# Earlier start of the score maxima and re-placed ring work in an attention kernel

**Profiler page.** One profiled execution on the slowest core, in us unless ns is written; L12 is line 12 of the kernel. 1 busy time (PEld: TensorE's weight loads), 2 busy tenths in 40 slices (PEclk: granted clock), 3 DMA queues, 4 the chain that ended last, 5 costly groups with the idle time before them and its releaser, 6 DMA issues.

```text
span 251.3 us, 10075 instructions
## 1 busy us (share of the span) xinstructions
PE 235.5 (94%) x4278; PEld 122.3 (49%) x4278; DVE 216.0 (86%) x590; ACT 186.6 (74%) x368; POOL 105.0 (42%) x169
## 2 busy tenths in 40 slices
PE   6789688989999999999999999999999999999963
PEld 6347254234445445554554455545545555564432
DVE  6799478999999999999998999899999989994172
ACT  2166803178989997889879888998887899899921
POOL 5558909736638575483323043105300530170120
PEclk9799979999999999999999999999999999999999
DMA  6725667200102722360045003501740120011503
GB/s 185 243 83 167 198 188 205 63 3 8 67 23 88 208 92 106 112 174 4 4 130 151 4 3 129 154 3 42 226 99 4 52 81 4 4 46 44 164 10 86
DMA packets 15878, 22.96 MB, mean 91 GB/s; under 512 B 1988, under 2 KB 10564, under 8 KB 15832
## 3 DMA queue, kind: packets, MB, share of 16 engines
q1 hardware_dynamic: 15764, 22.29, 29.2%
q10 hardware_dynamic: 68, 0.02, 0.0%
HBM read 13.70 MB, written 8.39 MB: 88 GB/s over the span
## 4 chain that ended last, share of the span: by engine, by line
PE 75%; DVE 13%; ACT 4%; DMA 4%; issue 2%; POOL 1%; SPq 0%; DVEq 0%
PE psA L969 24%; PE psB L969 23%; PE psV L1041 22%; DVE prod L851 6%; PE psB L957 2%; DMA rest<-o_scratch 2%; PE psB L924 1%; PE psA L1083 1%; DVE rest L864 1%; DVE prod L813 1%; DMA x_sb<-x 1%; DMA o_scratch<-ot 1%; ACT ring L732 1%; DVE stats L777 1%; DVE rot L820 1%
## 5 line engine op out<-in xcount | busy, mean ns | idle before, releaser
L851 DVE CUSTOM_DVE_ANT_0 prod<-psA,cmask 128x128 f32<-128x128 f32 (+7 forms) x256 | 178.1, 754 | 14.8 <-PE psA L969 13.7
L732 ACT ACTIVATE ring<-psB 128x512 f32<-128x512 f32 x288 | 153.7, 604 | 22.0 <-PE psB L969 19.0
L969 PE MATMUL psB<-qs,ks 128*32 128x512 bf16 (+3 forms) x1536 | 99.1, 327 | 0.1
L969 PE MATMUL psA<-ks,qs 128*32 128x512 bf16 (+3 forms) x1536 | 93.4, 329 | 2.8 <-DVE mx L851 2.5
L1041 PE MATMUL psV<-ring,va 128*32 128x512 f32 (+3 forms) x768 | 76.7, 487 | 0.3 <-POOL ring L576 0.3
L969 PEld LDWEIGHTS psB<-qs,ks 128*32 128x32 bf16 x1536 | 41.3, 96 | 47.3 <-ACT ring L732 21.7
L576 POOL TENSOR_SCALAR_AFFINE_SELECT ring<-ring 128x512 f32<-128x512 f32 x64 | 39.5, 637 | 42.9 <-ACT ring L732 42.7
L969 PEld LDWEIGHTS psA<-ks,qs 128*32 128x32 bf16 x1536 | 34.1, 96 | 37.6 <-DVE mx L851 20.2
L556 POOL CAST shifts<-mx 128x16 bf16<-128x16 f32 x16 | 3.2, 198 | 67.3 <-DVE mx L851 67.3
L1041 PEld LDWEIGHTS psV<-ring,va 128*32 128x32 f32 x768 | 22.2, 110 | 16.1 <-issue 7.7
L851 DVE DVE_READ_ACCUMULATOR2_ANT mx<- 128x1 f32 x256 | 21.4, 83 | 0.0
(11 more groups left out here) (95 smaller groups left out, 158.6 us busy)
## 6 DMA issues: line engine op xcount, KB each, us to landing
qs<-q_scratch SPq DMA_DIRECT2D x16, 288.0 KB
ks<-k_scratch SPq DMA_DIRECT2D x16, 288.0 KB
o_scratch<-ot SPq DMA_DIRECT2D x12, 256.0 KB, 2.2
q_scratch<-ot SPq DMA_DIRECT2D x20, 128.0 KB, 2.7
k_scratch<-ot SPq DMA_DIRECT2D x12, 128.0 KB, 2.1
x_sb<-x SPq DMA_DIRECT2D x4, 256.0 KB, 4.2
rope_sb<-rope SPq DMA_DIRECT2D x2, 512.0 KB, 6.6
rot<-o_scratch SPq DMA_DIRECT2D x3, 256.0 KB, 4.4
```

Source lines behind the costliest of these rows:

```text
L732: act.activation(ring[:, s % P_RING, k * HALF:(k + 1) * HALF], bank_b(e % B_RING), ACT.Exp)\
L851: last = dve.tensor_tensor_reduce(masked_scores[:, u % 2, at:at + w], psA[:, (u % 2) * SEQ + at:(u % 2) * SEQ + at + w], cmask[:, SEQ - w: ...
L969: mm = pe.matmul(psum[strip:strip + STRIP, at:at + size], keys[:, strip:strip + STRIP], queries, start=True, stop=True)
```

**Starting point.**

- profiled execution's own time / its span: 252.98 us / 251.3 us
- runs: 252.98, 250.8, 249.23 us
- TensorE busy: 235.5 us (94%)
- VectorE busy: 216.0 us (86%)
- ScalarE busy: 186.6 us (74%)
- GpSimd busy: 105.0 us (42%)
- chain that ended last: PE 75%, DVE 13%, ACT 4%, DMA 4%
- TensorE clock by 40 slices, tenths: 9799979999... (then 9 throughout)
- TensorE busy by slice, tenths: 6789688989999999999999999999999999999963

**Reference program.**

```python
xn = _layernorm(x)
Q, K, V = (split_heads(xn @ w.T) for w in (wq, wk, wv))
Q, K = _rope(Q, THETA), _rope(K, THETA)
scores = jnp.einsum('bhqd,bhkd->bhqk', Q, K) / sqrt(8)
scores = jnp.where(causal_mask, -jnp.inf, scores)
out = jnp.einsum('bhqk,bhkd->bhqd', softmax(scores), V)
x = x + out.reshape(B, N, D) @ wo.T + (xn @ CB.T) * (SCB / 127.0) + bias
```

**Change tried.** The last unit but one of round 0's maxima moves from ahead of the ring to the third bank of the ring. Most entries of the placement tables of all rounds move by a few banks (rows 0 to 2 of one table are shown; TURN_BANK, VALUE_BANK and SAVE_BANK change likewise, for instance 42 to 43, 7 to 8 and 24 to 25 in their first rows; a bank number in a unit row counts from the round before, so 38 in the first row is bank 2 of round 0). The fourth projection task and the transposes of the last four row tiles move behind the first units. One store of the third chunk is issued ahead of the first stack load. Four more transposes of the identity stand at the program's start.

```diff
@@ -69,48 +69,48 @@
 AHEAD = None
 UNIT_BANK = [
-    [AHEAD, AHEAD, AHEAD, AHEAD, AHEAD, AHEAD, AHEAD, AHEAD, AHEAD, AHEAD, AHEAD, AHEAD, AHEAD, AHEAD, AHEAD, AHEAD, AHEAD, AHEAD, AHEAD, AHEAD, AHEAD, 38],
-    [4, 5, 7, 8, 9, 9, 12, 14, 15, 16, 18, 19, 21, 23, 25, 27, 28, 29, 30, 31, 32, 35],
-    [0, 2, 4, 5, 7, 9, 10, 12, 14, 16, 17, 18, 18, 20, 22, 23, 25, 26, 27, 28, 30, 31],
...
+    [AHEAD, AHEAD, AHEAD, AHEAD, AHEAD, AHEAD, AHEAD, AHEAD, AHEAD, AHEAD, AHEAD, AHEAD, AHEAD, AHEAD, AHEAD, AHEAD, AHEAD, AHEAD, AHEAD, AHEAD, 38, 38],
+    [5, 7, 8, 9, 9, 10, 12, 14, 16, 17, 19, 21, 22, 24, 26, 28, 29, 30, 31, 32, 33, 35],
+    [0, 2, 4, 5, 7, 9, 10, 12, 14, 15, 16, 17, 17, 18, 20, 22, 25, 26, 27, 28, 29, 31],
...
-SPLIT_BANK = [[-3, 2], [-25, -5], [-17, -6], [-8, -8], [-25, -25], [-21, -21], [-12, -12], [-31, -6]]
-LATE_SPLIT = [[-2, 10, 27], [-2, 19, 28], [-2, 29, 50], [19, 59, 59]]
-LATE_BANK = [[6, 30], [9, 30], [32, 54], [55, 62]]
+SPLIT_BANK = [[-3, 4], [-20, -3], [-27, -4], [-18, -18], [-18, -18], [-19, -19], [-21, -21], [-18, -4]]
+LATE_SPLIT = [[-2, -1, 32], [-2, 18, 32], [-2, 23, 37], [20, 44, 59]]
+LATE_BANK = [[1, 8], [8, 30], [28, 31], [34, 52]]
...
 
 HALVES = [(0, 0), (0, 1), (1, ORDER[QUADS - 1][0])]
 LAST_HALF = ORDER[QUADS - 1][1]
-PROJECT_BANK = [261, 271, 290]
+PROJECT_BANK = [261, 271, 292]
 TURN_FIRST = 285
 GROUPS = 2
 TURNED = QUAD * (DH + 1)
 
 
 TASKS = [("v", 0), ("ffn", 0), ("late", 4), ("late", 5), ("v", 1), ("ffn", 1), ("max", 0), ("late", 6), ("late", 7)]
-FIRST_TASKS = 4
-
-TURN_AFTER = 1
+FIRST_TASKS = 3
+
+TURN_AFTER = 2
 ROWS3_FIRST = 4
-TASK_AFTER = {(4, 0): 4, (4, 1): 5, (5, 0): 6, (5, 1): 8, (6, 0): 9, (7, 0): 12, (7, 1): 14, (8, 0): 16, (8, 1): 18}
+TASK_AFTER = {(3, 0): 0, (3, 1): 1, (4, 0): 3, (4, 1): 4, (5, 0): 5, (5, 1): 7, (6, 0): 9, (7, 0): 11, (7, 1): 13, (8, 0): 15, (8, 1): 17}
 LATE = 4
 
 
@@ -421,9 +421,10 @@
                     .then_inc(o_loaded[h], 16)
 
             store_parts(0)
+            store_part(2, 0)
             sp.wait_ge(pads0_ready, 2)
             load_stack(0, 0)
-            for n, c in ((0, 2), (1, 2), (0, 3), (2, 2), (1, 3), (2, 3)):
+            for n, c in ((1, 2), (0, 3), (2, 2), (1, 3), (2, 3)):
                 store_part(c, n)
             load_stack(0, 1)
             sp.wait_ge(pads1_ready, 2)
@@ -925,7 +926,7 @@
                                    start=True, stop=True)
                     mm.then_inc(projected, 1)
 
-            for n in range(22):
+            for n in range(26):
                 pe.transpose(bank_a(3)[:, 0:P], ident[:, :], ident[:, :])
             turn_rows(0)
             pe.wait_ge(wq_scaled, 1)
```

More of the change, by code:

```diff
@@ L71 @@
 UNIT_BANK = [
-    [AHEAD, AHEAD, AHEAD, AHEAD, AHEAD, AHEAD, AHEAD, AHEAD, AHEAD, AHEAD, AHEAD, AHEAD, AHEAD, AHEAD, AHEAD, AHEAD, AHEAD, AHEAD, AHEAD, AHEAD, AHEAD, 38],
[7 rows of a table removed]
+    [AHEAD, AHEAD, AHEAD, AHEAD, AHEAD, AHEAD, AHEAD, AHEAD, AHEAD, AHEAD, AHEAD, AHEAD, AHEAD, AHEAD, AHEAD, AHEAD, AHEAD, AHEAD, AHEAD, AHEAD, 38, 38],
[7 rows of a table added]
 ]
 TURN_BANK = [
[L82 to L89, removed]
+    [AHEAD, 43],
+    [31, 40],
+    [27, 38],
+    [28, 38],
+    [23, 36],
+    [12, 38],
+    [29, 39],
+    [25, 39],
 ]
 VALUE_BANK = [
[8 rows of a table removed]
[8 rows of a table added]
 ]
 SAVE_BANK = [
[L102 to L109, removed]
-]
-SPLIT_BANK = [[-3, 2], [-25, -5], [-17, -6], [-8, -8], [-25, -25], [-21, -21], [-12, -12], [-31, -6]]
-LATE_SPLIT = [[-2, 10, 27], [-2, 19, 28], [-2, 29, 50], [19, 59, 59]]
-LATE_BANK = [[6, 30], [9, 30], [32, 54], [55, 62]]
+    [25, 49],
+    [23, 45],
+    [18, 46],
+    [19, 45],
+    [19, 49],
+    [22, 48],
+    [22, 43],
+    [18, 48],
+]
+SPLIT_BANK = [[-3, 4], [-20, -3], [-27, -4], [-18, -18], [-18, -18], [-19, -19], [-21, -21], [-18, -4]]
+LATE_SPLIT = [[-2, -1, 32], [-2, 18, 32], [-2, 23, 37], [20, 44, 59]]
+LATE_BANK = [[1, 8], [8, 30], [28, 31], [34, 52]]
 def place(i, bank):
```

**After the run.** New time over old: 1.0096, so slower.

The changed kernel takes 252.69 us (median of 16 runs, 250.72 to 254.19); the kernel before took 249.63 us in as many runs beside it (249.04 to 252.98). The ratio is 1.0096, 95% interval 1.0067 to 1.0125: about 1% slower, where 1% faster was forecast. (The ratio is taken from undisturbed runs and is not the quotient of the two medians, which is 1.0123.)

A forecast was written before the change was run, and what follows sets the result against it. TensorE was taken as gapless from about 60 us, with VectorE's round 0 maxima the chain before that. Gains of 2.0 (earlier start), 0.5 (moved unit) and 0.3 (clock) sum to 2.8 us, giving 248.0 us, range 245.2 to 250.6.

The forecast's parts named there:

- the first score unit 2.3 us earlier, of which about 2 us should stay: Ahead of the ring: unit placed before the fourth task starts about 26.4 us instead of 28.66; about 2 us should stay.
- A little later, behind the extra store: Ahead of the ring: the stack load is issued later, so the unit starts about 26.4 us, with TensorE free at 25.4.
- Its work there is only reordered, so the end moves by as much as the ring gets going earlier: From about 60 us: TensorE has no gap, busy all 30.00 us of a stretch, so an earlier ring carries to the end.
- the moved entries counted as nothing: Placement tables: the moved entries were given no term in the sum.
- The moved unit, 0.5 us net: Round 0: the 1.14 us unit no longer delays the first banks, but nearly full VectorE must still do it; 0.5 us net.
- The clock, 0.3 us: TensorE's clock drops near 9 and 33 us: more warm-up and a denser start may spare one; 0.3 counted from 0.9 us.
- The strongest way to slower: Ring: re-placed entries make TensorE wait about 1 us in each of eight rounds, ending at 256 us; slower given 0.02.

**Why the prediction was wrong.**

Forecast was 248.0 us, 2.8 us faster than the 250.8 us known then; measured was 252.69 against 249.63 us. The main cause of the slower time is two losses. The new prologue, in which the first score unit waits for a stack load with other work standing behind it, made round 1 start 1.2 us later in spite of the moved unit, where the forecast had it 2.5 us earlier (2.0 for the start, 0.5 for the moved unit). The new table entries made rounds 1 to 7 of the ring 1.3 us longer, where the forecast had nothing. These are read from one profile before and one after, both without a clock drop. Their spans differ by 3.1 us; the last 0.6 us lies behind the start of the last exponential (11.1 to 11.7 us). The same work took 12.2 us in another profile of the kernel before, so that part isn't put down to the change. Executions without a drop of the clock differ by about 2 us (251.21 against 249.1 to 249.4); most of the rest between the two medians is clock drops. Of its group the profiled execution of the changed kernel is the longest (251.85 us), and that of the kernel before (248.79 us) lies below its median, so the two losses read from them are rather too large than too small.

- **The step that failed most: the first score unit 2.3 us earlier, of which about 2 us should stay.** The 2.3 us was taken from a trace whose clock had dropped: there the unit started at 28.66 us, without a drop at 27.07. The changed kernel's unit started at 26.46, so the gain was 0.6 us. The forecast start of 26.4 us was met by luck: it was put together from TensorE free at 25.4 us and a 1.0 us wait, and measured were 24.1 us and a wait of 2.34 us for the stack load. Then nothing stayed. VectorE was idle 3.6 us between its first maximum and the first exponential, against 1.7 us before. With the new prologue and the old tables that stretch took 23.87 us against 21.65, and round 1 began 1.3 us later than before.
- **"A little later, behind the extra store".** The size of the delay was about right (1.16 us against 1.0), but not what it does. The new order puts the fourth projection task and the last transposes behind the unit that waits, so the transposes started at 30.70 instead of 28.84 us. With the store put back behind the load, the transposes started at 29.55 us, round 1 began at 74.01 us, level with before, and the kernel took 250.65 us. With the old task order and the early store, the first exponential was at 49.28 us, as before. So the early store costs nothing in the old order and 1.15 us in the new one.
- **"Its work there is only reordered, so the end moves by as much as the ring gets going earlier", with the moved entries counted as nothing.** The argument was that TensorE is busy for all of a 30 us stretch. In rounds 1 to 7 it was busy 161.98 of 162.00 us before and 163.20 of 163.30 after, for the same matmuls: full busy time did not mean that no time could be lost. The old kernel with most of the new entries that act in rounds 1 to 7, and nothing else changed, took 251.91 us (ratio 1.0078), those rounds 164.28 us against 161.96; the changed kernel with the old tables back had them at 161.96 again. That the entries cost is shown. The loss arises in rounds 1 to 3 (72.06 to 73.56 us), where the weight loads' waits for exponentials rose from 6.2 to 10.0 us; over all seven rounds they were 18.7 and 18.8 us with the old tables and 22.1 to 22.4 us with the new ones. That these waits carry the loss is likely but not shown, and which of the entries cost was not tried.
- The page "Perfetto Trace Analysis" of the Trainium skill, in the section Identifying the Most-Contended Engine, says that matmul busy share is not a good measure of how close TensorE is to roofline, and names MFU (the share of peak arithmetic) and the busy share of weight loads instead. This trace agrees on the first: by busy matmuls both kernels stand at 100%, while weight loads were busy 83.94 of 162.00 us (52%) before and 83.12 of 163.30 us (51%) after. That share hardly tells the two kernels apart here; the waits of the weight loads do.
- **The moved unit, 0.5 us net.** Counted from the first maximum, the new entries of round 0, this unit among them, brought the first exponential 1.13 us forward in the new prologue (23.87 to 22.74 us), and round 0 gave back 0.70 us of it. That leaves 0.4 us, near the forecast. In the old prologue the same entries brought nothing forward (21.64 against 21.65 us) and made round 0 0.3 us longer (25.02 against 24.70). The unit was never moved alone.
- **The clock, 0.3 us.** The two drops were those of one execution: the kernel before spans 247.1 us without them and 251.3 us with them, of which 3.1 us had been lost by the first exponential. The median of 250.8 us that the forecast started from held the execution with the drops among its three; 249.63 us would have been nearer. The change spared no drop: 32 of 49 executions of the changed kernel had a mean granted clock of 0.989 to 0.993.
- The strongest way to slower was named rightly, re-placed entries that make TensorE wait in the ring, but priced at 1 us in each round, where 1.3 us over seven rounds was measured, and the other loss, ahead of the ring, was not named.

**What to carry to other kernels.**

When an engine that executes in order is given a new instruction ahead of old ones, ask what that instruction waits for and what stands behind it: here a unit that started 0.6 us earlier made the transposes behind it 1.86 us later, because it waited for a load, and VectorE, though it started earlier, then stood idle 1.9 us more. A full busy row of TensorE is no proof that the order of its work is free; compare the length of the stretch and the waits of its weight loads, and give moved entries a term of their own in the sum. Take the starting point of a sum from a profile whose granted clock is that of the typical run.

**What the runs showed of the hardware.**

- A drop of TensorE's granted clock from 2.4 to 1.2 GHz came in one execution and not in another of the same program. Between 6.3 and 12.6 us the mean granted clock was 0.73 in the first profile of the kernel before and 1.00 in the second; six matmul records of the first projections took 4.51 us and 2.81 us. In both the engine had been idle 0.78 us just ahead of them, so that gap alone does not decide it. Nor does a further gap of 0.69 us, some 2 us earlier, that only the first had: a profile of the changed kernel with the old tables had one of 0.42 us there and no drop.
- The longer row of transposes at the start did not rid the kernel of drops. Of 49 executions of the changed kernel, 17 with a mean granted clock of 0.996 or more took 250.66 to 251.85 us, and 32 at 0.989 to 0.993 took 252.04 to 254.23 us. The median of the first group is 251.21 us, so the kernel's median of 252.69 us holds about 1.5 us of such drops. The transposes alone do not bring the drops: with the same row, the changed kernel with its store put back had none in 10 executions and with its old task order none in 5, while the kernel before had a mean clock below 0.996 in 8 of 18 and 7 of 22 executions beside them. What makes drops more frequent was not tried.
- The same ring with the same tables repeats to about 0.01 us, whatever went before: 163.26, 163.27, 163.26 and 163.27 us in four kernels with the new tables, 161.96 us in three profiles with the old (two of the kernel before, one of them with clock drops ahead of the ring, and one of the changed kernel with the old tables). Differences of a tenth of a microsecond in such a stretch can be read from single profiles. The stretch behind the last exponential's start is not so steady: 11.1 and 12.2 us in those two profiles of the kernel before.
